# Low parts of the keys: from GpSimd's transfer queue to SyncE's

## What was changed

SyncE issues the four transfers of a group's low keys, behind the eight of its high keys; it waits there for VectorE's subtraction. GpSimd's `low_keys`, with the small product that ordered it, is gone.

```diff
-            def high_keys(i, g):
+            def stack_keys(i, g):

                 sp.wait_ge(kt_hi, (i * NG + g + 1) * 2)
                 for pair in range(4):
                     rows = slice(pair * PC, (pair + 1) * PC)
                     for n in range(2):
                         sp.dma_start(kk[n * PC:(n + 1) * PC, g, pair, :, :], kh[rows, g, :, :]).then_inc(kk_ready[g], 16)
+                sp.wait_ge(kt_ready, (i * NG + g + 1) * 2 + 2)
+                for pair in range(4):
+                    rows = slice(pair * PC, (pair + 1) * PC)
+                    sp.dma_start(kk[2 * PC:3 * PC, g, pair, :, :], kl[rows, g, :, :]).then_inc(kl_ready[g], 16)

-            high_keys(0, 0)
-            high_keys(0, 1)
+            stack_keys(0, 0)
+            stack_keys(0, 1)
             for i in range(B):
                 for g in range(NG):
                     sp.wait_ge(c_ready, i * NG + g + 1)
                     if i + 1 < B:
                         load(i + 1, g)
                     keep(i, g)
-                high_keys(i, 2)
+                stack_keys(i, 2)
                 if i + 1 < B:
-                    high_keys(i + 1, 0)
-                    high_keys(i + 1, 1)
+                    stack_keys(i + 1, 0)
+                    stack_keys(i + 1, 1)
...
-            def low_keys(i, g):
-
-                pool.wait_ge(kt_ready, (i * NG + g + 1) * 2 + 2)
-                pool.wait_ge(ticked, i * NG + g + 1)
-                pool.tensor_tensor(tick[:, :], env.ones[:, 0:1], env.ones[:, 0:1],
-                                   ALU.mult).then_inc(ticked, 1)
-                for pair in range(4):
-                    rows = slice(pair * PC, (pair + 1) * PC)
-                    pool.dma_start(kk[2 * PC:3 * PC, g, pair, :, :], kl[rows, g, :, :]).then_inc(kl_ready[g], 16)
...
                     if i + 1 < B:
                         split(i + 1, g)
-                    if g == 0:
-                        low_keys(i, 2)
-                    elif i + 1 < B:
-                        low_keys(i + 1, g - 1)
```

More of the change, by code:

```diff
@@ L247, in linear_layers @@
         fl = sb("fl", [TT, 2, 2, 512], BF16)
-        tick = sb("tick", [P, 1], F32)
         kv1 = sb("kv1", [P, 2, 4, 33], F32)
@@ L281, in linear_layers @@
         kept = [sem(f"kept{g}") for g in range(NG)]
-        ticked = sem("ticked")
         wf_hi, wf_ready = sem("wf_hi"), sem("wf_ready")
@@ L428, in power @@
                                    ALU.pow).then_inc(n.rstd_ready, 1)
-            pool.sem_inc(ticked, 1)
             pool.wait_ge(w_own, 1)
@@ L439, in _ @@
             pool.memset(up[:, :, :], 0.0).then_inc(pads_zero, 1)
-            low_keys(0, 0)
-            low_keys(0, 1)
             for s in range(SLOTS):
```

## The computation

```python
k = heads(key, Wk, bk, Sk)
v = heads(value, Wv, bv, Sk)
k_prime = jax.nn.relu(jnp.einsum('bhnd,fd->bhnf', k, Wkf))
k_prime = k_prime * attention_mask[:, None, :, None]
kv = jnp.einsum('bhnf,bhne->bhfe', k_prime, v)
```

## Where the time went without the edit

| what | value |
|---|---|
| median of the runs | 2322.01 us |
| the profiled execution: time, span | 2319.6 us, 2317.8 us |
| mean granted clock of TensorE | 0.962 of full speed |
| 440 to 600 us: busy PE, DVE, ACT, POOL | 150.26, 120.46, 115.58, 51.17 of 160 us |
| 240 to 440 us: busy PE, DVE, ACT, POOL | 174.39, 175.03, 142.58, 83.84 of 200 us |
| transfers of the high keys, SyncE | 384 of 62.5 KB, 2.3 us to landing |
| transfers of the low keys, GpSimd | 192 of 62.5 KB, 2.3 us to landing |
| first features on TensorE | 27.6 us |

### Profiler output for the unedited kernel

One profiled execution on the slowest core, in us unless ns is written; L12 is line 12 of the kernel. 1 busy time (PEld: TensorE's weight loads), 2 busy tenths in 40 slices (PEclk: granted clock), 3 DMA queues, 4 the chain that ended last, 5 costly groups with the idle time before them and its releaser, 6 DMA issues. The chain is left out here.

```text
span 2317.8 us, 58001 instructions
## 1 busy us (share of the span) xinstructions
PE 2111.6 (91%) x24253; PEld 1662.6 (72%) x24318; DVE 1572.7 (68%) x3093; ACT 1184.7 (51%) x2119; POOL 1562.6 (67%) x1366
## 2 busy tenths in 40 slices
PE   5888888999869668899999999999999999987997
PEld 3666667777745356688888888888888888854454
DVE  4799988777745695566666666667666676654334
ACT  4767776767611326555555555555555555521111
POOL 5334334332226346799999999999999999972664
PEclk9999999999979688899999999999999999998999
DMA  6454554545332100000000000000000000001531
GB/s 176 123 165 121 169 169 123 156 126 144 98 119 76 55 1 28 34 29 29 28 2 28 28 29 28 28 24 6 29 29 28 28 28 2 29 10 61 152 117 37
DMA packets 91466, 156.15 MB, mean 67 GB/s; under 512 B 14673, under 2 KB 70702, under 8 KB 91206
## 3 DMA queue, kind: packets, MB, share of 16 engines
q1 hardware_dynamic: 85062, 140.14, 19.7%
q0 software_dynamic: 6144, 12.30, 2.1%
HBM read 89.94 MB, written 25.58 MB: 50 GB/s over the span
## 5 line engine op out<-in xcount | busy, mean ns | idle before, releaser
L2295 DVE SCALAR_TENSOR_TENSOR gc_s<-ps,gc_rk,gc_mask 128x224 f32<-128x224 f32 x768 | 304.8, 446 | 227.7 <-PE ps L2117 224.0
L412 POOL TENSOR_TENSOR ll_cl<-ll_c,ll_ch 128x1000 bf16<-128x1000 f32 x48 | 107.8, 2247 | 351.8 <-ACT ll_ch L664 351.8
L2038 POOL TENSOR_TENSOR gc_pl<-gc_s 128x896 bf16<-128x896 f32 x192 | 321.8, 1690 | 7.6 <-ACT gc_s L2241 7.5
L2230 ACT ACTIVATE x_chan<-ps,cols 128x512 f32<-128x512 f32 (+1 forms) x192 | 130.0, 677 | 346.1 <-PE ps L2083 345.8
L2134 PE MATMUL ps<-gc_vf,gc_s 128*112 128x129 bf16 x1536 | 285.2, 224 | 0.5 <-POOL gc_pl L2038 0.5
L2095 PE MATMUL ps<-shared_w,shared_raw 128*128 128x128 bf16 x4608 | 283.5, 218 | 0.0
L2134 PE MATMUL ps<-gc_vf,gc_pl 128*112 128x129 bf16 x1536 | 282.8, 221 | 0.0
L2134 PE MATMUL ps<-gc_vl,gc_s 128*112 128x128 bf16 x1536 | 282.3, 219 | 0.0
L2095 PEld LDWEIGHTS ps<-shared_w,shared_raw 128*128 128x128 bf16 x4608 | 270.6, 96 | 13.4 <-ACT gc_kf L2231 0.4
L2083 PE MATMUL ps<-shared_raw,shared_w 128*128 128x512 bf16 (+1 forms) x1088 | 262.6, 377 | 8.8 <-POOL gc_vf L2022 5.5
L2241 ACT ACTIVATE gc_s<-gc_s 128x896 f32<-128x896 f32 x192 | 182.9, 953 | 146.2 <-DVE gc_s L2329 143.2
(11 more groups left out here) (271 smaller groups left out, 5487.3 us busy)
## 6 DMA issues: line engine op xcount, KB each, us to landing
ll_c<-in_ctx_t SPq DMA_DIRECT2D x48, 500.0 KB, 6.3
ll_kk<-ll_kh SPq DMA_DIRECT2D x384, 62.5 KB, 2.3
shared_raw<-ctx_split SPq DMA_DIRECT2D x32, 750.0 KB, 5.2
ll_kk<-ll_kl POOLq DMA_DIRECT2D x192, 62.5 KB, 2.3
ctx_split<-ll_ch SPq DMA_DIRECT2D x48, 250.0 KB, 5.0
ctx_split<-ll_cl SPq DMA_DIRECT2D x48, 250.0 KB, 5.6
e_wtb<-e_rows SPq DMA_DIRECT2D x16, 448.0 KB, 5.4
e_w<-in_w1b SPq DMA_DIRECT2D x8, 736.0 KB, 4.9
```

The source lines that it names most:

```text
L2038: pool.tensor_tensor(pl[:, h, lo:hi, :], s[:, h, lo:hi, :], high_of(h, lo, hi, 0, QN), ALU.subtract).then_inc(p_ready, 1)
L2295: m = v.scalar_tensor_tensor(s[:, k % 2, t, :].rearrange("p (a q) -> p a q", q=S), ps[:, SC_BANK[j % 2], o:o + QN].rearrange("p (a q) -> p ...
```

## Expected

For the first 640 us a loop of slots between TensorE, ScalarE and VectorE sets the pace. Waits of 0.6 us for 14 images, 8 us, counted two thirds: 5 us, plus 1 us at the start: 2328 us, range 2320 to 2338.

## Timing with the edit

The edit cost 0.81% of the run time.

The change made the kernel slower: 2340.14 us median (four runs, 2336.11 to 2348.89) against 2322.58 us, a ratio of 1.0081 with a 95% interval of 1.0063 to 1.0099.

The account below looks back on a forecast made before the run.

Parts of the forecast that it names:

- Direction, place and delay: SyncE's four low-part issues delay the next image's load and two stores by 2.5 us; ScalarE's rounding waits; slower over 0.2%: 0.53.
- the wait of 0.6 us an image: ScalarE's rounding has 1.9 us to spare against 2.5 us delay, so waits 0.6 us; 14 images, 8 us.
- The path of the wait: After ScalarE's delayed rounding, GpSimd's subtraction follows at once and TensorE takes its result, so the wait reaches the path.
- the slots absorb a third of the waits: In the first stage's loop, only two thirds of the 8 us of waits were taken as loss: 5 us.
- Nothing taken from GpSimd is on the path: First 640 us: GpSimd's four issues and tiny product a group are off the path; it waits for ScalarE's rounding.
- The start: At the kernel's start the first low parts queue behind eight high ones on SyncE, losing another 1 us.
- The strongest other way, no wait at all: Rival: loads land faster or slots absorb the waits, keys arrive no later: 2321 us; within 0.2% had 0.37.

## Afterwards

### Why the prediction failed

**The main cause.** SyncE issues its transfers one after the other, and four more of them, 2.50 us, now stand ahead of the next image's load and its two stores. The second store then lands after ScalarE wants to overwrite its buffer; ScalarE waits 21.2 us in 13 images, and TensorE's clock falls behind seven of these waits. With the low parts of the middle group alone (the last that SyncE stacks before the load) moved to SyncE the kernel took 2350.24 us, with the other two groups alone 2322.02, with all of them on SyncE but the middle group's behind the load and its stores 2318.19, and with four 256-byte dummies ahead of the load and GpSimd's transfers untouched 2345.87, against 2321.25 before.

**Direction, place and delay: right.** The prediction took 4 x 0.63 = 2.5 us of delay for the load and the stores, named the second store as what lands last, ScalarE's rounding as what waits, and a loss as the likeliest outcome (2328 us). The trace has 2.50 us, that store and that wait. The transfers ahead of the load are the middle group's, where the prediction wrote the third group's; its sum does not depend on that.

**The step that failed: the wait of 0.6 us an image.** The prediction added up 0.6 us for each of 14 images, 8 us. ScalarE waited 21.2 us, which is 1.6 us in each of 13 images. The 0.6 us rested on landing times of 5.5 and 4.6 us from one stretch of 4 us, by which 5.9 us from the load's issue to the second store's landing would do for every image. In the kernel before, that took 5.9 to 7.0 us over 15 images, 6.4 in the mean, and the store landed 0.3 to 5.9 us ahead of the rounding (1.5 in the median). With 2.5 us taken off the slack of each image, the trace of the kernel before already gives an estimate of 13.3 us of waits. The rest came with the change: in the 13 images that waited, load and stores needed 6.3 to 8.0 us, 7.0 in the mean. In the image with 7.9 us the issue of the second store held SyncE for 3.13 us, instead of 0.47 in most; why is not shown.

**The path of the wait: not the one named.** The prediction let the wait reach TensorE through GpSimd's subtraction, whose result TensorE takes. Between 40 and 640 us TensorE never waited for that subtraction, before or after. The wait reached it through ScalarE's own next work and VectorE's low parts of the features: TensorE's waits for these grew from 44.0 to 58.6 us, and behind ScalarE's wait of 3.02 us it was idle for 3.27.

**The step that the slots absorb a third of the waits: not seen in any trace.** The prediction counted two thirds of the waits as lost. Instead the loop lost more than the waits: 32.3 us by its last rounding with 21.2 us of waits after the change, 23.7 with 21.3 when only the middle group's low parts moved, and 26.2 with 16.9 when the dummies stood ahead of the load. After the change, TensorE's granted clock in the 10 us behind the rounding was 0.66 or 0.83 of full speed in seven images, that is partly at 1.2 instead of 2.4 GHz; a 128x500 product took 0.62 us instead of 0.37. The seven images were 14.5 us longer than before, the other eight 4.1 us shorter. From the stage's first rounding of a next image to its last the clock was at its lower level for 17 us before, 51 after the change, 31 with the middle group's low parts alone and 44 with the dummies; what the loop lost beyond the waits and the later start was 10.4, 2.1 and 7.6 us in these three, in the same order. The Trainium skill says in "TensorE: Matmul & The Clock Gate", section "Part 1: The HAM clock gate", that "the default state is throttled, and activity releases the throttle"; the trace agrees in the image at 488 us, where the clock fell within the 3.27 us of idle, while in the image at 294 us it stayed up behind 2.62 us.

**Nothing taken from GpSimd is on the path: not quite.** Within the loop that held. But at the barrier behind the stage VectorE waited 6.73 us before and 2.45 after; it waited 6.1 to 11.3 us in the three experiments in which GpSimd issued transfers and 2.44 in the one in which it issued none. Some 4.3 us are gained there, which the prediction did not have.

**The start: forecast 1 us, measured 1.5.** TensorE's first features came at 29.1 instead of 27.6 us.

**The strongest other way, no wait at all, did not come**; it took another order of SyncE's issues to get there. The Trainium skill, "DMA: Bandwidth & Descriptors", section "Issuing engine by pattern", calls SyncE's path generally faster than GpSimd's; the traces agree only in part. The low parts took 2.0 us from issue to landing on SyncE's queue instead of 2.3 on GpSimd's, but before the change SyncE's high parts of the same size took 2.3 too, and an issue held SyncE for 0.59 us where it held GpSimd for 0.50. And the kernel became slower, because of what stood behind the transfers.

What stays open: the sum of the terms was read from the slowest of four runs, 2348.89 us; why the four differ by 12.8 us, where before's differ by 3, was not traced. The median run lost 17.6 us; if it gained the same 4.3 at the barrier, its loop lost about 22 (an estimate), hardly more than the 21.2 us of waits of the traced run. That a low clock makes the images longer is read from traces, where the two go together; no run kept the clock up behind a wait.

### What to carry to other kernels

Ask of a transfer moved to another engine's queue not only when it lands itself, but which transfers are issued behind it and who waits for them: each issue delays all of them by its time, whatever its size. Put the issues with the least slack first: ahead of the load, the middle group's low parts landed 2.8 to 8.4 us before their use (4.4 in the median), while the second store had had 1.5 us to spare in the median before the change, and 0.3 at the least. Take the slack from the spread of many images, not from one. Price a wait that idles TensorE at its length or above it (in the three slower traces the loop lost 1.1 to 1.5 us for each us waited, without the later start), since the clock may fall behind it.

### What the runs showed of the hardware

- A transfer of 32 x 4 values and one of 62.5 KB cost SyncE the same time to issue: four took 2.49 and 2.50 us, and the median of one is 0.59 us for both.
- The barrier at the end of the stage cost more where GpSimd had issued transfers in the stage, in one trace of each kernel: VectorE waited 2.44 and 2.45 us without any, 6.08 with 64 of them, 6.73 twice with 192, and 11.31 with 128. GpSimd's own drain, an instruction at the end of the stage, starts late there (658.3 us before, 4.5 us behind the end of the last copy; 688.0 us after, 0.3 us behind it). The small products that ordered GpSimd's transfers are gone together with them, so the two are not told apart. The runs do not show what GpSimd does until then, nor why 128 took longest.
